# A token's row scattered once, with its normalised halves carried from the first expert pass to the second

### Which function is being tuned?

```python
x = x + gnn(layernorm(x), adj)
# the expert layer, on layernorm(x):
logits = flat @ router_w.T
probs = softmax(logits)
topk_probs, topk_idx = top_k(probs, 2)
topk_probs = topk_probs / (sum(topk_probs) + 1e-9)
h1 = einsum('nc,ehc->neh', flat, w1)
h3 = einsum('nc,ehc->neh', flat, w3)
y = einsum('neh,ech->nec', silu(h1) * h3, w2)
out = x + einsum('ne,nec->nc', gates, y)
```

### What does the change do?

A token's row, with its halves, is scattered once, to the first expert's region. The first pass loads whole rows, and its result scatter writes residual, second gate, second destination and the halves to `joined`, which is 258 instead of 130 columns wide. The second pass transposes its halves from `joined`. All its loads wait, at its first tile, for every scatter of the first pass. At that tile TensorE, ScalarE and VectorE finish the products and results of the last two first-pass tiles before they start on the tile itself; of that the diff shows VectorE's part, and ScalarE's `hidden_high` and TensorE's second product move ahead in the same way.

```diff
-SUM = XN - X2
+CARRIED = ROW - X2
-    routed = [nc.dram_tensor("routed_first", [XROWS, ROW], F32).ap(), nc.dram_tensor("routed_second", [XROWS, ROW - XN], F32).ap()]
-    joined = nc.dram_tensor("joined", [XROWS + SL * P, SUM], F32).ap()
+    routed = nc.dram_tensor("routed", [XROWS, ROW], F32).ap()
+    joined = nc.dram_tensor("joined", [XROWS + SL * P, CARRIED], F32).ap()
...
-        tile = [carve(GT * XN).rearrange("p (b c) -> p b c", b=GT) for _ in range(TL)]
+        tile = [carve(GT * ROW).rearrange("p (b c) -> p b c", b=GT) for _ in range(TL)]
...
+        def opens_second(st, off=0):
+
+            return st.bounded and st.g(off) == NT
...
-            fills = ([(routed[0], 0, ROW)], [(routed[1], XN, ROW), (joined, X2, XN)])
+            fills = ((routed, 0, ROW), (joined, X2, ROW))
...
                 if st.bounded and st.g() == NT:
-                    sp.wait_ge(fill_landed[1], (NE + 1) * 2 * 16)
+                    sp.wait_ge(fill_landed[1], (NE + 1) * 16)
+                    for lane in range(SL):
+                        sp.wait_ge(out_scattered[lane], scattered_before(NT, lane))
                 if st.has(0):
...
-                    xn_rows = routed[k][bass.ds(row_of(st, 0), TW), (XN, 0)[k]:(ROW, ROW - XN)[k]].bitcast(F16)
+                    xn_rows = (routed, joined)[k][bass.ds(row_of(st, 0), TW), (XN, XN - X2)[k]:(ROW, CARRIED)[k]].bitcast(F16)
                     sp.dma_start_transpose(tT[q], xn_rows).then_inc(tT_landed[q], 16)
...
-                        sp.dma_start(tile[l][:, :, 0:XN], routed[0][bass.ds(row_of(st, 0), TW), 0:XN].rearrange("(r p) c -> p r c", p=P)).then_inc(tile_landed[l], 16)
+                        sp.dma_start(tile[l][:, :, :], routed[bass.ds(row_of(st, 0), TW), :].rearrange("(r p) c -> p r c", p=P)).then_inc(tile_landed[l], 16)
                 if st.has(-2) and st.second(-2):
                     l = st.lane(-2, TL)
-                    if st.bounded and st.g(-2) == NT:
-                        for lane in range(SL):
-                            sp.wait_ge(out_scattered[lane], scattered_before(NT, lane))
...
                         for b in which:
-                            for k, at in enumerate((0, XN)):
-                                pool.indirect_dma_start(routed[k], bass.IndirectOffsetOnAxis(ap=slot[p][:, b, k:k + 1], axis=0),
-                                                        rows[p][:, b, at:ROW], None).then_inc(scattered[p], 16)
+                            pool.indirect_dma_start(routed, bass.IndirectOffsetOnAxis(ap=slot[p][:, b, 0:1], axis=0),
+                                                    rows[p][:, b, 0:ROW], None).then_inc(scattered[p], 16)
...
-                    to, width = (out, P) if st.second(-2) else (joined, SUM)
+                    to, width = (out, P) if st.second(-2) else (joined, CARRIED)
...
             def tile_body(st):
+                if opens_second(st):
+                    hidden_low(st, -1, 2)
+                    result(st, -2)
+                    result(st, -1)
                 if st.has(0):
                     hidden(st, 0, 0)
-                if st.has(-1):
+                if st.has(-1) and not opens_second(st):
                     hidden_low(st, -1, 2)
...
+                if st.has(-2) and not opens_second(st) and not opens_second(st, -1):
+                    result(st, -2)
```

More of the change, by code:

```diff
@@ L483, in load_vectors @@
                 sp.dma_start(bmraw[0:2, :], b_msg.rearrange("(a c) -> a c", a=1).to_broadcast([2, P])).then_inc(s_rawv, 16)
-            fills = ([(routed[0], 0, ROW)], [(routed[1], XN, ROW), (joined, X2, XN)])
+            fills = ((routed, 0, ROW), (joined, X2, ROW))
             def fill(k, row):
-                for to, c0, c1 in fills[k]:
-                    sp.dma_start(to[bass.ds(row, TW), :].rearrange("(r p) c -> p r c", p=P),
-                                 filler[:, c0:c1].unsqueeze(1).to_broadcast([P, GT, c1 - c0])).then_inc(fill_landed[k], 16)
+                to, c0, c1 = fills[k]
+                sp.dma_start(to[bass.ds(row, TW), :].rearrange("(r p) c -> p r c", p=P),
+                             filler[:, c0:c1].unsqueeze(1).to_broadcast([P, GT, c1 - c0])).then_inc(fill_landed[k], 16)
             def body(st):
@@ L574, in tile_body @@
                             after_apart(sp, *scattered_by(st, -TL, b))
-                        sp.dma_start(tile[l][:, :, 0:XN], routed[0][bass.ds(row_of(st, 0), TW), 0:XN].rearrange("(r p) c -> p r c", p=P)).then_inc(tile_landed[l], 16)
+                        sp.dma_start(tile[l][:, :, :], routed[bass.ds(row_of(st, 0), TW), :].rearrange("(r p) c -> p r c", p=P)).then_inc(tile_landed[l], 16)
                 if st.has(-2) and st.second(-2):
                     l = st.lane(-2, TL)
-                    if st.bounded and st.g(-2) == NT:
-                        for lane in range(SL):
-                            sp.wait_ge(out_scattered[lane], scattered_before(NT, lane))
                     for b in range(GT):
                         after_apart(sp, *scattered_by(st, -2 - TL, b))
-                    sp.dma_start(tile[l][:, :, X2:XN], joined[bass.ds(row_of(st, -2), TW), :].rearrange("(r p) c -> p r c", p=P)).then_inc(tile_landed[l], 16)
+                    sp.dma_start(tile[l][:, :, X2:XN], joined[bass.ds(row_of(st, -2), TW), 0:XN - X2].rearrange("(r p) c -> p r c", p=P)).then_inc(tile_landed[l], 16)
             tile_loop(sp, tile_body)
@@ L704, in _ @@
             for p in range(LANES):
-                pool.wait_ge(scattered[p], NG // LANES * TOPK * GB * 16)
+                pool.wait_ge(scattered[p], NG // LANES * GB * 16)
             pool.sem_inc(routed_landed, 1)
@@ L831, in tile_body @@
             def tile_body(st):
+                if opens_second(st):
+                    hidden_high(st, -1, 2)
                 if st.has(0):
                     silu(st, 0)
-                if st.has(-1):
+                if st.has(-1) and not opens_second(st):
                     hidden_high(st, -1, 2)
@@ L959, in body @@
                     r = rows[st.lane(-1, LANES)]
-                    after(dve, scattered[st.lane(-1, LANES)], st.turn(-1, LANES) * TOPK * GB * 16)
+                    after(dve, scattered[st.lane(-1, LANES)], st.turn(-1, LANES) * GB * 16)
                     dve.tensor_tensor(r[:, :, X2:X2 + P], graphs(bank[6][:, :]), xring[:, st.lane(-1, LANES), :, :], ALU.add).then_inc(x2_ready, 1)
@@ L1120, in hidden_low, with result @@
                 dve.tensor_tensor(hidl[s][c], hid[c], hidh[s][c], ALU.subtract).then_inc(hidl_ready, 1)
+            def result(st, off):
+                s, l, k = st.side(off), st.lane(off, TL), int(st.second(off))
+                if st.has(off - 2):
+                    for b in range(GT):
+                        after(dve, *scattered_by(st, off - 2, b))
+                after(dve, tile_landed[l], (st.turn(off, TL) + 1) * 16)
+                t0 = GT * ((st.par + off) % (SL // GT))
+                dve.tensor_tensor(dest[s], tile[l][:, :, (D1, D2)[k]].bitcast(I32), trash[k][:, t0:t0 + GT], ALU.min)
+                after(dve, y_ps, st.g(off) + 1)
+                for b in range(GT):
+                    g1 = (G1, G2)[k]
+                    x2 = tile[l][:, b, X2:X2 + P]
+                    ins = dve.scalar_tensor_tensor(out=x2, in0=bank[6 + s][:, b * P:(b + 1) * P], scalar=tile[l][:, b, g1:g1 + 1],
+                                                   in1=x2, op0=ALU.mult, op1=ALU.add)
+                ins.then_inc(yo_ready, 1)
             def tile_body(st):
+                if opens_second(st):
+                    hidden_low(st, -1, 2)
+                    result(st, -2)
+                    result(st, -1)
                 if st.has(0):
                     hidden(st, 0, 0)
-                if st.has(-1):
+                if st.has(-1) and not opens_second(st):
                     hidden_low(st, -1, 2)
@@ L1384, in chunk, with second_product @@
                 ins.then_inc(h13_ps, 1)
+            def second_product(st):
+                s, e = st.side(-1), expert_of(st, -1)
+                after(pe, yo_ready, st.g(-3) + 1)
+                for c in range(EC):
+                    after(pe, hidl_ready, st.g(-1) * EC + c + 1)
+                    at = bass.ds(e * (EC * P) + c * P, P)
+                    for b in range(GT):
+                        o = bank[6 + s][:, b * P:(b + 1) * P]
+                        cols = slice(b * P, (b + 1) * P)
+                        pe.matmul(o, hidh[s][c][:, cols], w2h[:, at], start=c == 0 and b == 0, stop=False)
+                        pe.matmul(o, hidh[s][c][:, cols], w2l[:, at], start=False, stop=False)
+                        ins = pe.matmul(o, hidl[s][c][:, cols], w2h[:, at], start=False, stop=c == EC - 1 and b == GT - 1)
+                ins.then_inc(y_ps, 1)
             def tile_body(st):
+                if opens_second(st):
+                    second_product(st)
                 if st.has(0):
```

### Where does the old version spend its time?

One profiled execution on the slowest core, in us unless ns is written; L12 is line 12 of the kernel. 1 busy time (PEld: TensorE's weight loads), 2 busy tenths in 40 slices (PEclk: granted clock), 3 DMA queues, 4 the chain that ended last, 5 costly groups with the idle time before them and its releaser, 6 DMA issues.

```text
span 1272.0 us, 38862 instructions
## 1 busy us (share of the span) xinstructions
PE 1146.3 (90%) x11076; PEld 923.5 (73%) x11077; DVE 1001.7 (79%) x3695; ACT 730.1 (57%) x1619; POOL 771.8 (61%) x781
## 2 busy tenths in 40 slices
PE   4899999999999999999999952799999979999995
PEld 3677767777777776777777741689888858898884
DVE  4488888888888888888888763688888858888884
ACT  4465655666656566565656521466666646666663
POOL 4255676666766676676667662366666645666665
PEclk8899999999999999999999975999999989999998
DMA  3043111212112121121229714655565435455452
GB/s 116 10 128 123 63 64 46 73 48 64 60 50 72 44 70 54 52 73 42 74 69 192 181 49 136 142 135 128 121 134 130 115 83 117 126 134 128 114 143 61
DMA packets 221425, 119.75 MB, mean 94 GB/s; under 512 B 126983, under 2 KB 210546, under 8 KB 221234
## 3 DMA queue, kind: packets, MB, share of 16 engines
q1 hardware_dynamic: 202034, 74.72, 25.4%
q0 software_dynamic: 19328, 44.22, 10.6%
HBM read 41.86 MB, written 53.68 MB: 75 GB/s over the span
## 4 chain that ended last, share of the span: by engine, by line
PE 55%; issue 15%; DVE 11%; POOL 10%; DMA 4%; SPq 3%; ACT 2%; DVEq 0%; POOLq 0%; ACTq 0%
PE bank L1173 7%; PE bank L1174 7%; PE bank L1175 7%; PE bank L1381 5%; PE bank L1383 5%; PE bank L1382 5%; PE bank L1287 3%; PE bank L1406 3%; PE bank L1407 3%; PE bank L1408 2%; POOL out_dram L717 2%; POOL joined L717 2%; DVE arena L940 1%; DVE arena L869 1%; PE bank L1323 1%
## 5 line engine op out<-in xcount | busy, mean ns | idle before, releaser
L1381 PE MATMUL bank<-arena,wh 128*128 128x256 f16 x852 | 235.3, 276 | 38.9 <-DMA arena<-routed_first 23.3
L824 ACT ACTIVATE arena<-bank 128x256 f32<-128x256 f32 x426 | 162.9, 382 | 187.2 <-PE bank L1383 182.2
L1174 PE MATMUL bank<-h1space,gwh 128*128 128x244 f16 (+5 forms) x960 | 238.5, 258 | 0.0
L1175 PE MATMUL bank<-h1space,gwl 128*128 128x244 f16 (+5 forms) x960 | 238.4, 257 | 0.0
L1173 PE MATMUL bank<-h1space,gwh 128*128 128x244 f16 (+5 forms) x960 | 235.5, 257 | 0.0
L1382 PE MATMUL bank<-arena,wh 128*128 128x256 f16 x852 | 234.8, 276 | 0.0
L1383 PE MATMUL bank<-arena,wl 128*128 128x256 f16 x852 | 234.8, 276 | 0.0
L1114 DVE SCALAR_TENSOR_TENSOR arena<-bank,arena 128x256 f32<-128x256 f32 x426 | 178.8, 420 | 69.9 <-ACT arena L824 65.3
L717 POOL DMA_INDIRECT joined<-arena x142 | 142.5, 1004 | 113.1 <-DVE arena L1145 65.2
L717 POOL DMA_INDIRECT out_dram<-arena x142 | 140.9, 992 | 90.7 <-issue 50.2
L829 ACT ACTIVATE arena<-arena 128x256 f16<-128x256 f32 x426 | 174.5, 410 | 14.8 <-DVE arena L1114 12.7
(11 more groups left out here) (219 smaller groups left out, 2856.8 us busy)
## 6 DMA issues: line engine op xcount, KB each, us to landing
arena<-routed_first SPq DMA_DIRECT2D x71, 132.0 KB
arena<-joined SPq DMA_DIRECT2D x71, 130.0 KB
xring<-in_x_dram SPq DMA_DIRECT2D x32, 256.0 KB, 2.8
arena<-in_adj_dram SPq DMA_DIRECT2D x32, 256.0 KB, 3.2
routed_first<-filler SPq DMA_DIRECT2D x9, 260.0 KB, 4.2
expert_weights<-wh SPq DMA_DIRECT2D x3, 768.0 KB, 5.5
expert_weights<-wl SPq DMA_DIRECT2D x3, 768.0 KB, 8.8
joined<-arena POOLq DMA_INDIRECT x142
```

Of the source, the lines that this page charges most:

```text
L1174: pe.matmul(o, gwh[:, wt, :], xl, start=False, stop=False)
L1175: return pe.matmul(o, gwl[:, wt, :], xh, start=False, stop=last)
L1381: pe.matmul(o, hi[:, at], xh, start=True, stop=False)
```

### How fast was the old version?

| | before |
|---|---|
| median of 3 runs (lowest, highest) | 1278.4 us (1277.47, 1280.16) |
| profiled execution, its own time and span | 1273.8 us, 1272.0 us |
| PE busy | 1146.3 us (90%) |
| VectorE (DVE) busy | 1001.7 us (79%) |
| GpSimd (POOL) busy | 771.8 us (61%) |
| ScalarE (ACT) busy | 730.1 us (57%) |
| DMA moved | 119.75 MB, mean 94 GB/s |
| mean granted clock | 0.966 |

### What happened to the run time?

Run time went up by 1.4%.

The changed kernel takes 1296.1 us (median of 4 runs, 1292.9 to 1297.2) against 1277.9 us (1275.8 to 1280.2) of the kernel before in the same rounds: ratio 1.0138, 95% interval 1.0112 to 1.0164, about 18 us slower. The profiled spans are 1272.0 and 1291.1 us, 19.1 us apart.

The account below looks back on a forecast made before the run. It took the last first-pass scatter, timed by GpSimd, to bound the second pass's start, with DMA work mostly hidden. Sum: 1278.4 + 9 (meeting) - 1.5 (handover) + 5 (DMA) + 1 (clock, transposes) = about 1292 us, range 1281 to 1308.

Parts of the forecast that it names:

- its two mechanisms: Expert passes: three tiles lost where they meet, 9 us net; extra DMA work of first-pass loads and scatters, 5 us.
- The meeting, forecast 9 us net: Between expert passes: second-pass transposes wait for the last scatter, three tiles fewer behind it, 9.4 us more, 9 net.
- The handover, forecast 1.5 us back: Graph stage to first pass: SyncE waits only 0.3 us for scatters; with shorter issue, 1.5 us given back.
- The graph stage, forecast to give nothing back: Graph stage: GpSimd has slack and TensorE's wait ends with VectorE, so removing a scatter returns about nothing.
- the rival of a gain of 30 us: Graph stage: GpSimd's relief removes TensorE's wait, 30 us over 32 steps, giving about 1262 us; faster had chance 0.07.
- The DMA work of the carried halves, forecast 5 us in the first tiles: First pass: 262 KB more a tile, DMA share near 0.9, mostly hidden, but 5 us lost in the first tiles.
- The 1 us set down for the clock and for slower strided transposes: Added to the sum: 1 us slower for clock and strided transposes.

### Why was the prediction right?

The forecast was 1292 us, in a range of 1281 to 1308; measured were 1296.1. Direction, size and one of its two mechanisms held; the other cost was right in sign, too small, and put in the wrong place. That the number came so near is in part luck: the first pass cost 12.3 us where 5 were set down, and smaller gains elsewhere took off some of the difference.

**The main cause.** The change made the kernel 1.38% slower because it cost twice in the expert stage: 12.3 us in the first pass, where the added traffic made result scatters land later (median 3.35 instead of 2.74 us from issue) and VectorE, with only two destination buffers, waited for them; and 10.7 us at the meeting of the passes, where three tiles of the second pass could no longer be worked on while the last scatters landed. The handover (1.9 us) and the second pass (2.4 us) gave little back, each no more than executions differ by in these stages where nothing was changed. Carrying the halves alone, with the old wait and both graph-stage scatters, cost 20.4 us; the new wait alone, with nothing carried, cost 8.6 us.

**The meeting, forecast 9 us net: right.** The reasoning was that the last result scatter sets when the second pass can start, and that three tiles of 3.1 us were hidden behind it. The meeting, from the last result scatter of the first pass to the first of the second, grew from 8.3 to 19.0 us in the changed kernel, and to 19.6 with the wait alone. TensorE began the fourth tile of the second pass 8.3 us after that last scatter before and 17.8 us after it in the changed kernel, 9.4 more. That GpSimd sets the last scatter's time held too: VectorE did stand idle for 3.2 us before the last result, but GpSimd's six last scatters still went out 1.3 us apart, one behind the other. Two things that the forecast missed partly cancelled: TensorE started again 5.8 us after the last scatter where it had taken 8.3, 2.5 us sooner and not 0.5, but then, with no load of the second pass issued ahead, waited twice more for rows, 4.6 us.

**The handover, forecast 1.5 us back: right in sign, its size not settled.** First chunk at 787.1 us instead of 789.0, but the executions of five kernels with the graph stage as before ranged from 788.1 to 791.1. SyncE's issues for it, the fills above all, had only been 0.3 us ahead of the scatters' end, so it could not give much.

**The graph stage, forecast to give nothing back: right.** TensorE's wait for VectorE there was 11.6 us in 13 steps, before 12.3, so the rival of a gain of 30 us fell; GpSimd's busy time dropped from 772 to 644 us and nobody had been waiting for it.

**The DMA work of the carried halves, forecast 5 us in the first tiles: the step that failed.** It argued that TensorE is fed four tiles ahead, so that busier DMA engines mostly hide. TensorE's waits for first-pass loads did not grow (23.3 us before, 19.6 after). But the forecast looked only at DMA that brings data in. The program also keeps something for a result scatter until it has landed, the buffer with its destinations, and there were two of those. The DMA share rose from 0.57 to 0.78 (850 to 1000 us), and a tile went from 3.16 to 3.36 us evenly through the pass, 0.2 x 60 = 12 us between tiles 10 and 70; from the first chunk to the scatter of tile 10, where the 5 us were expected, it took 52.5 us before and 52.6 after. The proof is one edit: with four destination buffers the changed kernel took 1265.2 us, 8 us less than the original and about 26 less than itself, though its DMA share was higher (0.88) and its scatters landed later still (3.83 us). A sign of it stood in the trace before: VectorE waited 10.8 us between 820 and 1020 us for scatters to land, in 15 waits. It was thin slack about to be used up, and in time it was a cost already: four buffers made the original 7.6 us faster.

The 1 us set down for the clock and for slower strided transposes has nothing to show for it: the mean granted clock was 0.966 before and 0.967 after, and the second pass took no longer (221.0 against 223.3 us). No run parts the transposes from the rest.

The Trainium skill, in "DMA: Bandwidth & Descriptors" (section "Anatomy of one DMA — SWDGE (gpsimd) path"), puts most of the fixed 2 us of such a DMA down to the confirmation of its last write, behind which the semaphore comes, and under "Latency and other measured facts" it says that a lighter load on the memory makes this shorter. The traces agree in direction: landings took a median of 2.74 us before, 3.15 us with wider loads beside unchanged scatters and 3.35 us with both wider, and wider loads beside unchanged scatters raised VectorE's waits for landings from 10.8 to 17.7 us. By the bytes alone the page's fit would add an estimated 0.15 us to a scatter of 66 KB more; the median grew by 0.61 us, 0.41 of it with no byte added to the scatter.

**What stays open.** The two costs measured alone, carrying and waiting, add up to 29 us, the whole change cost 18. Against carrying alone, the changed kernel is 4.6 us faster at the opening of the first pass, with one fill a tile instead of two (11.3 instead of 15.9 us to the first scatter), 3.2 at the handover, and 3.0 between tiles 10 and 70 (3.36 against 3.41 us a tile), where no run shows why. How much the removed scatter gives in all was not settled: the changed kernel with it put back lay about 8 us higher by the ratios, with some 6 us of uncertainty, but 1.7 us by the profiled spans. And whether VectorE had to wait for the landing at all, before it wrote new destinations, was not tried.

### What carries over to other kernels?

Before you move traffic onto a DMA, list what the program keeps for that DMA until it has landed: not the data tile alone (eight deep here), but also its address list and its semaphore (both two tiles deep here). Then ask which engine waits for each: the address list was waited for by VectorE, whose results TensorE needs, and cost the time; the semaphore was waited for by GpSimd, which had slack, and with four address lists its waits of 10.2 us in 150 slowed nobody. When a busy engine's short waits for landings are spread thinly over a loop, double that buffer first: four words a partition were worth 26 us in the changed kernel, where the change itself had cost 18, and 7.6 us in the original. And when a later stage is made to depend on an earlier one's last result, count the units of work that used to run behind that landing; their time is the price, and it does not show as a longer idle stretch.

### What did the runs show of the hardware?

An indirect scatter cost GpSimd about the same whatever its width: median 0.96 us for rows of 520 bytes and 0.96 us for rows of 1032 bytes (128 rows each), with 0.30 us between two. What grew was the time to the landing, and not by the scatter's own width alone: a median of 2.74 us became 3.15 when only the loads beside it were wider, and 3.35 when both were. And the DMA engines sustained 217 GB/s at a share of 0.88 over 150 us of the first pass, transposing loads among them, without starving TensorE (146.9 of 150 us busy), so a high DMA share by itself was no sign of a DMA-bound stretch.
